# Graph attention in float32: transposes in batches of four tiles, three small TensorE products on column halves, longer straight-line loops

## The edit

- Four tiles are transposed by TensorE every second cycle instead of two in each, a cycle later (T_LAG 3), into a PSUM tile of twice the size; ScalarE copies the four at once. They come ahead of the fold in the code.
- Fold, row sums and column maxima use weights of 128 partitions by 64 columns, written to either half of the output partitions, as the product with the values does: 8 matmuls instead of 2 for the fold, 4 accumulating ones instead of 8 for the sums, 2 instead of 8 for the maxima. VectorE's addition of two sums falls away and `own` has a column for each range.
- ScalarE's and VectorE's steady loops hold 32 cycles instead of 8; TensorE's loop over pairs of heads holds 128 cycles written out instead of two inner loops of 8. TensorE's loop within head 0 stays.

```diff
-T_LAG = 2
+T_LAG = 3
+UNROLLED = 4
...
-    c.delta = sb("delta", [P, QT], F32)
+    c.side = sb("side", [P, RANGES * QT], F32)
...
-    pt = psum("pt2", [P, 2, TB, P])
+    pt = psum("pt2", [P, 4, TB, P])
...
-        with eng.Fori(2, PAIRS) as p:
+        for p in range(2, UNROLLED):
             for k in range(CPP):
                 cycle(p, k)
+        with eng.Fori(1, PAIRS // UNROLLED) as q:
+            for j in range(UNROLLED):
+                for k in range(CPP):
+                    cycle(UNROLLED * q + j, k)
...
                 if summed and v == 0:
-                    pe.wait_ge(s_den, old + 1)
+                    pe.wait_ge(s_rden, old + 1)
                 if there:
                     ge(pe, s_max, n)
                     scores(2 * n + 1, s, a, 2 * w + 1, 1, e)
+                u, s, a, w, turning = cycle_at(p, k, T_LAG)
+                if turning and w % 2 == 1:
+                    pe.wait_ge(s_exp, 2 * u + 2)
+                    ge(pe, s_pt, u - 1)
+                    for m in range(4):
+                        for y in range(TB):
+                            last = pe.matmul(pt[:, m, y, :], pr[a][:, 2 * w - 2 + m, XW + y * P:XW + (y + 1) * P],
+                                             c.ident[:, :], is_transpose=True, start=True, stop=True)
+                    last.then_inc(s_t, 2)
                 u, s, a, w, done = cycle_at(p, k, O_LAG)
                 if done and w == 0:
                     pe.wait_ge(s_o, s + 1)
                     for b in range(RB):
-                        last = pe.matmul(po[:, a, b * P:b * P + DH], o_sb[:, a, b * P:(b + 1) * P], c.fold[:, :],
-                                         start=True, stop=True)
+                        for half in range(2):
+                            q = b * P + half * DH
+                            last = pe.matmul(po[half * DH:(half + 1) * DH, a, b * P:b * P + DH],
+                                             o_sb[:, a, q:q + DH], c.fold[:, :], start=True, stop=True)
                     last.then_inc(s_fold, 1)
-                u, s, a, w, turning = cycle_at(p, k, T_LAG)
-                if turning:
-                    pe.wait_ge(s_exp, 2 * u + 2)
-                    ge(pe, s_pt, u)
-                    for m in range(2):
-                        for y in range(TB):
-                            last = pe.matmul(pt[:, m, y, :], pr[a][:, 2 * w + m, XW + y * P:XW + (y + 1) * P],
-                                             c.ident[:, :], is_transpose=True, start=True, stop=True)
-                    last.then_inc(s_t, 1)
...
-                    for j in range(TPB):
+                    for j in range(2):
                         for half in range(2):
-                            dims = slice(half * DH, (half + 1) * DH)
-                            last = pe.matmul(ps[QT * j:QT * j + QT, 1, half, DH:DH + RB], c.delta[dims, :],
-                                             rsum[dims, a, :].rearrange("p (b j) -> p b j", j=TPB)[:, :, j],
-                                             start=True, stop=True)
+                            last = pe.matmul(ps[half * DH:(half + 1) * DH, 1, 0, 2 * RANGES:2 * RANGES + RB],
+                                             c.side[:, QT * j:QT * j + DH],
+                                             rsum[:, a, :].rearrange("p (b j) -> p b j", j=TPB)[:, :, 2 * half + j],
+                                             start=j == 0, stop=j == 1)
                     last.then_inc(s_sum, 1)
...
-                    for r in range(RANGES):
-                        for half in range(2):
-                            dims = slice(half * DH, (half + 1) * DH)
-                            last = pe.matmul(ps[QT * r:QT * r + QT, 1, half, 0:4], c.delta[dims, :],
-                                             own_max[dims, k % 2, :, :].rearrange("p m g -> p (m g)"),
-                                             start=True, stop=True)
+                    for half in range(2):
+                        last = pe.matmul(ps[half * DH:(half + 1) * DH, 1, 0, 0:2 * RANGES], c.side[:, DH:2 * DH],
+                                         own_max[:, k % 2, :, :].rearrange("p m r -> p (m r)"),
+                                         start=True, stop=True)
                     last.then_inc(s_col, 1)
...
             def whole_head(h, e, loaded):
-                for k in range(CPP):
-                    cycle(SPH // 2 * h, k, e, head=loaded)
-                with pe.Fori(1, SPH // 2) as j:
+                for j in range(SPH // 2):
                     for k in range(CPP):
-                        cycle(SPH // 2 * h + j, k, e)
+                        cycle(SPH // 2 * h + j, k, e, head=loaded if j == 0 else None)
...
-                        dve.tensor_reduce(nmax[:, k % 2, :], ps[:, 1, :, 0:4].rearrange("p h (m g) -> p m h g", g=2),
-                                          AX.XY, ALU.max, negate=True).then_inc(s_max, 1)
+                        dve.tensor_reduce(nmax[:, k % 2, :],
+                                          ps[:, 1, 0, 0:2 * RANGES].rearrange("p (m r) -> p m r", r=RANGES),
+                                          AX.X, ALU.max, negate=True).then_inc(s_max, 1)
...
-                        dve.tensor_reduce(den[:, a, :], ps[:, 1, :, DH:DH + RB].rearrange("p h b -> p b h"),
-                                          AX.X, ALU.add).then_inc(s_den, 1)
-                        dve.wait_ge(s_den, s + 1)
                         ge(dve, s_att, s - 1)
-                        dve.reciprocal(rden[:, a, :], den[:, a, :]).then_inc(s_rden, 1)
+                        dve.reciprocal(rden[:, a, :], ps[:, 1, 0, 2 * RANGES:2 * RANGES + RB]).then_inc(s_rden, 1)
...
-            with dve.Fori(MASK_PAIRS, PAIRS) as p:
-                for k in range(CPP):
-                    cycle(p, k)
+            with dve.Fori(MASK_PAIRS // UNROLLED, PAIRS // UNROLLED) as q:
+                for j in range(UNROLLED):
+                    for k in range(CPP):
+                        cycle(UNROLLED * q + j, k)
...
-                if turning:
+                if turning and w % 2 == 1:
                     act.wait_ge(s_t, u + 1)
-                    if w == 0:
+                    if w == 1:
                         ge(act, s_pv, BURSTS * (s - 2) + BURSTS)
-                    act.activation(pt_sb[:, a, 2 * w:2 * w + 2, :, :], pt[:, :, :, :], ACT.Copy).then_inc(s_pt, 1)
+                    act.activation(pt_sb[:, a, 2 * w - 2:2 * w + 2, :, :], pt[:, :, :, :], ACT.Copy).then_inc(s_pt, 2)
```

More of the change, by code:

```diff
@@ L271, in _ @@
             pool.memset(c.fold[:, :], 0.0).then_inc(c.s_ident, 1)
-            pool.memset(c.delta[:, :], 0.0).then_inc(c.s_ident, 1)
-            for n, (tile, width, base) in enumerate([(c.fold, DH, 0), (c.fold, DH, -DH)]
-                                                    + [(c.delta, QT, -QT * r) for r in range(RANGES)]):
+            pool.memset(c.side[:, :], 0.0).then_inc(c.s_ident, 1)
+            quarters = [c.side[:, QT * g:QT * g + QT] for g in (0, 2, 3)]
+            for n, (tile, width, base) in enumerate([(c.fold[:, :], DH, 0), (c.fold[:, :], DH, -DH)]
+                                                    + [(quarter, QT, -QT * r) for quarter in quarters
+                                                       for r in range(RANGES)]):
                 pool.wait_ge(c.s_ident, 4 + n)
-                pool.affine_select(out=tile[:, :], in_=tile[:, :], compare_op=ALU.not_equal, fill=1.0,
+                pool.affine_select(out=tile, in_=tile, compare_op=ALU.not_equal, fill=1.0,
                                    base=base, pattern=[[-1, width]], channel_multiplier=1).then_inc(c.s_ident, 1)
@@ L322, in attention @@
     cmax = sb("cmax", [P, 2, 2])
-    own = sb("own", [P, 2])
-    own_max = sb("own_max", [P, 2, 2, 2])
+    own = sb("own", [P, RANGES])
+    own_max = sb("own_max", [P, 2, 2, RANGES])
     nmax = sb("nmax", [P, 2, 2])
     rsum = sb("rsum", [P, 2, TILES])
-    den = sb("den", [P, 2, RB])
     rden = sb("rden", [P, 2, RB])
     ps = psum("ps", [P, 2, 2, KW])
-    pt = psum("pt2", [P, 2, TB, P])
+    pt = psum("pt2", [P, 4, TB, P])
     po = psum("po", [P, 2, KW])
-    s_qk, s_msk, s_own_max, s_col, s_max, s_exp, s_xt, s_t, s_pt, s_pv, s_o, s_sum, s_den, s_fold, s_rden, s_att = (
+    s_qk, s_msk, s_own_max, s_col, s_max, s_exp, s_xt, s_t, s_pt, s_pv, s_o, s_sum, s_fold, s_rden, s_att = (
         sem(f"s_{n}") for n in ("qk", "masked", "own_max", "columns", "max", "exp", "x_turned", "t", "pt", "pv",
-                                "o", "sum", "den", "fold", "rden", "att"))
+                                "o", "sum", "fold", "rden", "att"))
     s_own = sem("s_own")
@@ L493, in cycle @@
                     dve.wait_ge(s_msk, 2 * n + 2)
-                    dve.tensor_tensor(own_max[:, k % 2, :, :], cmax[:, k % 2, :].unsqueeze(2).to_broadcast([P, 2, 2]),
-                                      own[:, :].unsqueeze(1).to_broadcast([P, 2, 2]), ALU.mult)\
```

(4 more changed lines are left out.)

## The computation

```
q = x1.reshape(n, 8, 64).transpose(1, 0, 2) * SCALE
k = x2.reshape(n, 8, 64).transpose(1, 0, 2)
vv = v.reshape(n, 8, 64).transpose(1, 0, 2)
scores = jnp.einsum('hnd,hmd->hnm', q, k)
scores = jnp.where(adj > 0, scores, NEG_FILL)
attn = jax.nn.softmax(scores, axis=-1)
out = jnp.einsum('hnm,hmd->hnd', attn, vv)
...
h = jnp.maximum(_layernorm(x, axis=-1), 0.0)
x = x + _L0_gnn_ref(h, L0_gnn_x2, L0_gnn_v, adj)
```

## Where the time went without the edit

| | before |
|---|---|
| time, median of 3 | 3393.78 us (3387.66 to 3394.77) |
| the profiled execution: time, span | 3393.17 us, 3391.5 us |
| PE busy | 3195.7 us (94%) |
| DVE busy | 2963.8 us (87%) |
| ACT busy | 1947.5 us (57%) |
| granted TensorE clock, mean | 0.982 |

### Its profile

How to read it: one execution, slowest core, us unless ns; L and a number is a source line. 1 busy time by engine, 2 the same in 40 slices (tenths; PEclk the granted TensorE clock), 3 DMA queues, 4 the chain that set the end, 5 groups by cost and what they waited for, 6 DMA issues and landing times. The chain is left out here.

```text
span 3391.5 us, 103555 instructions
## 1 busy us (share of the span) xinstructions
PE 3195.7 (94%) x40192; PEld 1755.4 (52%) x40192; DVE 2963.8 (87%) x5309; ACT 1947.5 (57%) x3380; POOL 155.4 (5%) x293
## 2 busy tenths in 40 slices
PE   2799999999999999999999999999998999699999
PEld 1344445444455454454454544545544444588887
DVE  4799999999999999899999989999997666789996
ACT  2566666666666666566666656666665222355553
POOL 1122100000000000000000000000000000111110
PEclk9899999999999999999999999999999999799999
DMA  8899943334334333433343343333332332798886
GB/s 232 221 214 219 259 145 114 120 124 146 113 117 147 123 121 112 138 116 121 123 147 112 119 134 122 122 119 115 120 121 68 98 110 79 143 182 178 180 179 129
DMA packets 312496, 475.19 MB, mean 140 GB/s; under 512 B 184384, under 2 KB 225344, under 8 KB 282688
## 3 DMA queue, kind: packets, MB, share of 16 engines
q1 hardware_dynamic: 280000, 389.61, 36.7%
q0 software_dynamic: 31696, 81.81, 12.4%
q10 hardware_dynamic: 688, 2.10, 0.2%
HBM read 406.32 MB, written 67.11 MB: 140 GB/s over the span
## 5 line engine op out<-in xcount | busy, mean ns | idle before, releaser
L553 ACT ACTIVATE pr<-pr,nmax 128x1024 f32<-128x1024 f32 x1024 | 1168.3, 1142 | 682.4 <-DVE nmax L505 678.0
L673 DVE CUSTOM_DVE_ANT_0 pr<-ps,mask 128x1024 f32<-128x1024 f32 x1024 | 1212.3, 1221 | 99.6 <-PE ps L369 63.0
L369 PE MATMUL ps<-k_st,q_st 64*32 64x512 f32 x16384 | 1013.4, 598 | 53.4 <-issue 42.8
L502 DVE STREAM_TRANSPOSE pr<-pr 128x768 f32<-128x768 f32 x1024 | 989.8, 969 | 0.6 <-ACT pr L553 0.6
L425 PE MATMUL po<-pr,v_st 128*64 128x256 f32 x6144 | 747.8, 385 | 1.1 <-issue 0.7
L425 PEld LDWEIGHTS po<-pr,v_st 128*64 128x64 f32 x6144 | 407.3, 136 | 231.8 <-issue 65.2
L369 PEld LDWEIGHTS ps<-k_st,q_st 64*32 64x32 f32 x16384 | 301.2, 105 | 328.2 <-issue 309.2
L1085 PE MATMUL p_o<-y_hi,keep_t 128*128 128x512 f32 x1024 | 402.4, 393 | 37.5 <-ACT keep_t L1043 37.5
L1085 PE MATMUL p_o<-y_lo,keep_t 128*128 128x512 f32 x1024 | 401.4, 392 | 0.0
L401 PEld LDWEIGHTS pt<-ident,pr 128*128 128x128 f32 x2048 | 222.2, 144 | 325.0 <-ACT pr L553 317.6
L560 ACT ACTIVATE pt_sb<-pt 128x512 f32<-128x512 f32 x512 | 300.7, 587 | 77.6 <-PE pt L401 76.6
(11 more groups left out here) (76 smaller groups left out, 1650.0 us busy)
## 6 DMA issues: line engine op xcount, KB each, us to landing
mask<-mask_scr SPq DMA_DIRECT2D x224, 1024.0 KB, 5.0
weights<-in_adj POOLq DMA_DIRECT2D x128, 256.0 KB, 7.2
mask_scr<-mask SPq DMA_DIRECT2D x64, 512.0 KB, 4.6
weights<-mask_scr POOLq DMA_DIRECT2D x128, 256.0 KB, 6.2
q_st<-q_scr SPq DMA_DIRECT2D x256, 64.0 KB, 4.5
xs<-in_x SPq DMA_DIRECT2D x4, 2048.0 KB, 27.9
q_scr<-qt SPq DMA_DIRECT2D x32, 256.0 KB, 7.5
att_scr<-att_sb SPq DMA_DIRECT2D x128, 64.0 KB, 4.5
```

What stands on the lines that cost most here:

```text
L369: last = pe.matmul(ps[QT * r:QT * r + QT, m, half, :], q_st[dims, a, QT * j:QT * j + QT], c.k_st[e][dims, r, :], start=True, stop=True)
L502: dve.transpose(columns, columns).then_inc(s_xt, 1)
L553: act.activation(pr[a][:, j, :], pr[a][:, j, :], ACT.Exp, bias=nmax[:, (k - 1) % 2, m:m + 1], accum_out=rsum[:, a, j:j + 1]).then_inc(s_ex ...
L673: return dve.tensor_tensor_reduce(out=out, in0=scores, in1=mask, scale=1.0, scalar=LOWEST, op0=ALU.add, op1=ALU.max, accum_out=top)
```

## Expected

TensorE was taken to set the pace, with VectorE close behind. From 3393.8 us, 44 (transposes), 22 (loop turns) and 8 (fold) were subtracted, giving about 3320 us, 8 times in 10 between 3275 and 3378 us.

## Measured

Run time stayed within half a per cent, down by 0.39%.

The changed kernel takes 3381.07 us (median of 6 runs, 3377.68 to 3383.54) against 3394.28 us for the kernel before (6 runs): a ratio of 0.9961, 95% interval 0.9948 to 0.9974. It is faster, but by 13 us instead of the 74 us forecast. The profiled execution has a span of 3378.1 us.

What follows compares the result with a forecast made beforehand.

Steps and rivals of the forecast that it cites:

- the 49 short turns: TensorE, heads 1 to 7: loop turns of 0.44 us each vanish when the loop is written out, 22 us saved.
- the stall of longer bodies: VectorE's and ScalarE's 32-cycle loops: 14 turns of 6.7 us would cost 94 us, about 3414 us; slower given chance 0.12.
- The transposes: TensorE: eight at once cost 1.01 us against 1.18 us, saving 0.17 us in two cycles, 44 us in 512.
- VectorE's limit: VectorE's chain from column maxima to the end of the next own_max: a cycle cannot be much under 4.13 us.
- The column maxima and sums: TensorE's products for maxima and row sums: fewer but wider loads, taken as neutral.
- 8 us, all for the fold: TensorE's fold needs no own tile mode: 0.25 us a step, 32 us in 128 steps; VectorE's limit leaves perhaps 8.
- The written-out loop of TensorE: TensorE, heads 1 to 7: 49 loop turns of 0.44 us each vanish, 22 us saved.

## Looking back

### Why the prediction was wrong

The forecast was 3320 us; measured were 3381 us. The main cause is VectorE's steady loop of 32 cycles: set back to 8 cycles alone, it brings the changed kernel to 3317.05 us, and added alone to the kernel before it costs 68.6 us.

- **The step that failed: the longer loop bodies were taken to be free on VectorE.** The forecast counted only the 49 short turns that TensorE would lose, and put the stall of longer bodies among the ways to the other side, with a chance of 0.12 for a slower kernel. The stall came, in 13 turns at some 5 us: VectorE stood still for about 4.9 us before the first masked tile of its loop, TensorE then waited 4.07 us, and the granted clock was 0.68 over the 5.4 us after. The forecast had the evidence: TensorE's own longest loop stood still for 6.7 us at its turn, its short one for 0.44 us. The stall was sized there at 6.7 us in 14 turns, 94 us; setting VectorE's loop back won 64 us. ScalarE's long loop, which was thought to stall in the same way, costs nothing that can be measured (3316.06 us with it set back too, 3317.05 without).
- **The transposes, forecast at 44 us gained, lose time by themselves.** Alone in the kernel before, they make it 38 us slower. That eight transposes hold TensorE for 1.02 us and not for two times 0.59 was right. Wrong was to let that stand as time won. The forecast put a cycle without transposes at 4.17 us on average, just at VectorE's limit of 4.13 us. With the batches alone the one without fold took 4.36 us, where TensorE's own work would allow 3.98: VectorE's chain from one cycle's maxima to the next took 4.37 us, with the row sums' two operations in it and 0.15 us behind own_max that the limit had left out. And the fold lost the neighbour whose tile mode it shared (0.59 us instead of 0.44).
- **The column maxima and sums, taken as neutral, were the larger part of the gain in the cycles looked at.** With all loops short, transposes in batches and the three products on column halves took 3331.98 us, 60 us less than before; the batches alone took 3432.23 us. So on top of the batches the column halves are worth about 100 us, where the forecast had 8 us, all for the fold. In four cycles they save 0.67 us: 0.42 us in the three cycles without the fold, and 0.25 us in the fold's, as it falls from 0.59 to 0.29 us. The maxima now have the tile mode of the value products ahead of them and are 4 records instead of 16; they and the scores behind them come 0.16 us earlier in a cycle with transposes. Which of the two brings it stays open, since the change of mode now stands behind the maxima. The sums were not tested apart from the maxima.
- **The written-out loop of TensorE, 22 us, was nearly right**: 16 us, since 3331.98 us with all loops short became 3316.06 us with TensorE's alone written out.

The forecast of 3320 us is close to what the kernel takes without VectorE's long loop (3317.05 us), but that is luck: batches that lose 38 us alone were counted as 44 us gained, and column halves worth about 100 us as 8.

The Trainium skill, in "Runtime: NRT & Kernel Launch", section "Instruction fetch mechanics", says that a taken branch to a target outside the two pages held forces a fetch before execution goes on, and that kernels prefer full unrolling where possible for that reason. The traces here agree with the first half: 102 transfers on VectorE's instruction queue (queue 14) with a body of 32 cycles, 23 with 16 and 21 with 8, and a stop only with 32. The second half holds where a loop's turns disappear, as most of TensorE's did (16 us); for a loop that remains, writing out past what the engine holds cost 64 us. In "TensorEngine Tiling (Array Packing)", section "Key Properties", the Trainium skill says that a change of tiling mode drains TensorE. Two numbers here fit that: the fold costs 0.44 us beside transposes of its own mode and 0.59 us alone, and the maxima begin 1.78 us instead of 1.88 us after value products of their own mode. The drain itself is not seen in these rows.

### What to carry to other kernels

A loop body on an engine near the critical path should be written out only as far as the engine keeps it: look at the instruction queues of the page and at the first instruction of the body, where a wait once per turn, mostly without a releaser, gives the refetch away. Small products on TensorE are worth laying out as few matmuls in the tile mode of the large one next to them (about 100 us here, both together), and moving work into batches can break up such neighbours. Where two engines are within a few per cent of each other, work taken out of every second cycle must be priced cycle by cycle, with the other engine's chain as a floor.

### What the runs showed of the hardware

VectorE's body of 118 instructions (8 cycles in the kernel before) and one of 230 (16 cycles) ran without a stop at the turn; one of 458 (32 cycles) stopped for about 4.9 us. TensorE's 0.44 us at the turn of an 8-cycle body is no such fetch: in the kernel before, neither instruction queue moved anything between 510 and 740 us, while TensorE had six such waits of at most 0.5 us. And VectorE's stop cost more than its length: 4.88 us became 5.7 us. TensorE, idle for 4.07 us, came back at a granted clock of 0.68, and its scores took 2.70 us instead of 1.95; that this is the whole of the difference is not shown.
